# Attention: the causal mask of the row maxima inside their score products, and the value products in two runs

### What is the reference?

```python
scores = jnp.einsum('bgrqd,bgkd->bgrqk', qg, k) * SCALE
causal = jnp.triu(jnp.ones((s, s), dtype=bool), k=1)
scores = jnp.where(causal, jnp.finfo(scores.dtype).min, scores)
attn = jax.nn.softmax(scores, axis=-1)
out = jnp.einsum('bgrqk,bgkd->bgrqd', attn, v)
```

### What was edited?

The mask was added by a second product (identity times a 128x128 matrix of 0 and -1e30) into the diagonal block of each maxima product. Now q and k have 26 more rows below row 98 that hold factors whose product is the mask; the columns left of the diagonal block go through 96 rows, and the diagonal block goes through all 124. Rows 96 and 97 of k stay at -1 and those of q are cleared when a unit is loaded, until its maxima come. The value products of key blocks 0 and 1 run behind the fifth exponential piece, those of blocks 2 and 3 behind the tenth.

```diff
+LEVELS, LEVEL_STEP = 5, 25
+MASK_ROWS = -(-P // LEVELS)
+TOP_ROW = 6 * HD
+MASKED = TOP_ROW + 2 + MASK_ROWS
...
+    level, group = np.arange(P) % LEVELS, np.arange(P) // LEVELS
+    row = np.arange(MASK_ROWS)[:, None]
+    query_mask = np.where(row == group, np.float32(2.0) ** (-LEVEL_STEP * level.astype(np.float32)), 0)
+    key_mask = -np.where(row <= group, np.float32(2.0) ** (
+        LEVEL_STEP * np.where(row == group, level, LEVELS).astype(np.float32)), 0)
...
-    TURN_AT, WEIGH_AT = 5, {9: (0, 1, 2, 3)}
+    TURN_AT, WEIGH_AT = 5, {4: (0, 1), 9: (2, 3)}
...
+                def clear_tops(j):
+                    sp.dma_start(q[j][TOP_ROW:TOP_ROW + 2, :, :], query_mask[0:2, :, :]).then_inc(loaded[j], 16)
...
                         load(u + 3, (j + 3) % 4)
+                        clear_tops((j + 3) % 4)
...
                     if n == 0 and half == 0:
-                        pe.wait_ge(loaded[j], (u - j) * 24 + 96)
+                        if isinstance(u, int) and u < 4:
+                            pe.wait_ge(masks_in[j], 32)
+                        pe.wait_ge(loaded[j], (u - j) * 28 + 96)
...
                     for head, qb, at in sweeps[n][half]:
-                        width = (qb + 1) * P
-                        pe.matmul(bank[:, at:at + width], q[j][0:96, head, qb * P:(qb + 1) * P], k[j][0:96, 0:width],
-                                  start=True, stop=False)
-                        last = pe.matmul(bank[:, at + width - P:at + width], ident16[:, :], causal16[:, :],
-                                         start=False, stop=True)
+                        width = qb * P
+                        if qb:
+                            pe.matmul(bank[:, at:at + width], q[j][0:TOP_ROW, head, qb * P:(qb + 1) * P],
+                                      k[j][0:TOP_ROW, 0:width], start=True, stop=True)
+                        last = pe.matmul(bank[:, at + width:at + width + P],
+                                         q[j][0:MASKED, head, qb * P:(qb + 1) * P],
+                                         k[j][0:MASKED, width:width + P], start=True, stop=True)
...
+                for j in range(4):
+                    act.dma_start(q[j][TOP_ROW:MASKED, :, :], query_mask).then_inc(masks_in[j], 16)
+                    act.dma_start(k[j][TOP_ROW:MASKED, :], key_mask).then_inc(masks_in[j], 16)
```

More of the change, by code:

```diff
@@ L55, in host_constants @@
     q, k = np.arange(P)[:, None], np.arange(P)[None, :]
+    level, group = np.arange(P) % LEVELS, np.arange(P) // LEVELS
[3 more added lines that the diff above has]
+        LEVEL_STEP * np.where(row == group, level, LEVELS).astype(np.float32)), 0)
+    query_mask = np.concatenate([np.zeros((2, P)), query_mask]).astype(np.float32)
+    key_mask = np.concatenate([np.full((2, P), -1), key_mask]).astype(np.float32)
+    bf16_bits = lambda a: (np.ascontiguousarray(a).view(np.uint32) >> 16).astype(np.uint16)
     inv = np.float32(1.0) / np.float32(10000.0) ** (np.arange(0, HD, 2, dtype=np.float32) / np.float32(HD))
@@ L64, in host_constants @@
         "c_mix": np.ascontiguousarray(mix),
-        "c_causal": np.where(k > q, np.float32(-1e30), np.float32(0)).astype(np.float32),
+        "c_query_mask": np.tile(bf16_bits(query_mask), (1, GR * TB)).reshape(2 + MASK_ROWS, GR, S),
+        "c_key_mask": np.tile(bf16_bits(key_mask), (1, TB)),
         "c_rope": np.ascontiguousarray(rope.astype(np.float32)),
@@ L1267, in attention @@
     out = net.head_rows()
+    query_mask, key_mask = net.dram["c_query_mask"].bitcast(BF16), net.dram["c_key_mask"].bitcast(BF16)
     order = [("A", 0), ("B", 0), ("A", 1), ("B", 1), ("C", 0), ("A", 2), ("B", 2), ("A", 3), ("B", 3), ("C", 2)]
@@ L1285, in attention @@
         probs = [sb(f"probs{j}", [P, UN, S]) for j in range(2)]
-        ident16 = sb("ident16", [P, P], BF16)
-        causal16 = sb("causal16", [P, P], BF16)
         top = [sb(f"top{j}", [P, GR, TB]) for j in range(2)]
@@ L1296, in attention @@
         ps_top = ps_o[0:GR * TB, 0, :]
-        const_ready = sem("const_ready")
         v_const = sem("v_const")
+        masks_in = [sem(f"masks_in{j}") for j in range(4)]
         loaded = [sem(f"loaded{j}") for j in range(4)]
@@ L1335, in put_tops @@
                     for a in range(2):
-                        sp.dma_start(q[j][6 * HD + a:6 * HD + a + 1, :, :], top_rows[j % 2][:, a, :]
+                        sp.dma_start(q[j][TOP_ROW + a:TOP_ROW + a + 1, :, :], top_rows[j % 2][:, a, :]
                                      ).then_inc(tops_in[j], 16)
@@ L1352, in _ @@
                     load(u + 3, (u + 3) % 4)
+                    clear_tops((u + 3) % 4)
                     put_tops(u + 1, (u + 1) % 4, u < 3)
@@ L1361, in _ @@
             def _(pool):
-                pool.wait_ge(v_const, 12)
+                pool.wait_ge(v_const, 8)
                 def keep_causal(block, columns):
@@ L1388, in _ @@
             def _(pe):
-                pe.wait_ge(const_ready, 2)
-                pe.wait_ge(v_const, 12)
+                pe.wait_ge(v_const, 8)
                 def max_bank(u, j, n, half, first):
                     if n == 0 and half == 0:
-                        pe.wait_ge(loaded[j], (u - j) * 24 + 96)
+                        if isinstance(u, int) and u < 4:
+                            pe.wait_ge(masks_in[j], 32)
+                        pe.wait_ge(loaded[j], (u - j) * 28 + 96)
                     if half == 0 and not (first and n < 2):
@@ L1418, in exp_unit @@
                         width = (TB - kb) * P
-                        last = pe.matmul(bank[:, at:at + width], k[j][0:98, kb * P:(kb + 1) * P],
-                                         q[j][0:98, head, kb * P:S], start=True, stop=True)
+                        last = pe.matmul(bank[:, at:at + width], k[j][0:TOP_ROW + 2, kb * P:(kb + 1) * P],
+                                         q[j][0:TOP_ROW + 2, head, kb * P:S], start=True, stop=True)
                     last.then_inc(t_scored, 1)
@@ L1525, in _ @@
                 for j in range(4):
-                    dve.memset(k[j][96:98, :], -1.0).then_inc(v_const, 1)
                     dve.memset(v[j][:, :, :], 0.0).then_inc(v_const, 1)
-                dve.wait_ge(v_const, 8)
+                dve.wait_ge(v_const, 4)
                 for j in range(4):
                     dve.memset(v[j][:, :, HD:HD + 1], 1.0).then_inc(v_const, 1)
-                dve.tensor_copy(ident16[:, :], net.ident[:, :]).then_inc(const_ready, 1)
-                weights.wait(dve)
-                dve.tensor_copy(causal16[:, :], weights.causal[:, :]).then_inc(const_ready, 1)
                 def reduce(u, j, n, first):
@@ L1612, in out_weights @@
     ahead.w_in = ahead.tile("w_in", [P, KC, C], source.rearrange("(k p) c -> p k c", p=P))
-    ahead.causal = ahead.tile("causal", [P, P], net.dram["c_causal"])
     return ahead
```

### What did one profiled run look like?

One profiled execution on the slowest core, in us unless ns is written; L12 is line 12 of the kernel. 1 busy time (PEld: TensorE's weight loads), 2 busy tenths in 40 slices (PEclk: granted clock), 3 DMA queues, 4 the chain that ended last, 5 costly groups with the idle time before them and its releaser, 6 DMA issues. The chain is left out here.

```text
span 2271.4 us, 43839 instructions
## 1 busy us (share of the span) xinstructions
PE 2016.1 (89%) x15328; PEld 1624.8 (72%) x15328; DVE 1617.3 (71%) x3064; ACT 1286.5 (57%) x2255; POOL 712.3 (31%) x689
## 2 busy tenths in 40 slices
PE   6969776999987999999997658999984799999997
PEld 5858633566656788899997325666572699999997
DVE  3867766888837776756664778888757777777775
ACT  3434443777753443355654545777731488888885
POOL 2323200323310000068876001332300255555553
PEclk8989997999998999999999778999996899999999
DMA  4000034222204100066564442222115377777773
GB/s 131 1 0 0 0 82 114 59 57 62 61 8 149 51 29 19 11 115 119 114 86 64 133 117 64 62 60 55 36 51 162 125 229 226 227 217 212 227 227 84
DMA packets 176887, 218.59 MB, mean 96 GB/s; under 512 B 34169, under 2 KB 152610, under 8 KB 176354
## 3 DMA queue, kind: packets, MB, share of 16 engines
q1 hardware_dynamic: 146402, 175.19, 25.1%
q0 software_dynamic: 30336, 41.44, 11.1%
HBM read 161.25 MB, written 54.79 MB: 95 GB/s over the span
## 5 line engine op out<-in xcount | busy, mean ns | idle before, releaser
L1502 ACT ACTIVATE L_attn_probs<-L_attn_ps_t 128x512 f32<-128x512 f32 x640 | 359.7, 597 | 76.3 <-PE L_attn_ps_t L1419 67.8
L1401 PE MATMUL L_attn_ps_m<-L_attn_k,L_attn_q 96*128 96x512 bf16 (+3 forms) x1024 | 275.2, 310 | 29.5 <-DMA L_attn_k<-L_k_parts 27.4
L1366 POOL TENSOR_SCALAR_AFFINE_SELECT L_attn_probs<-L_attn_probs 128x512 f32<-128x512 f32 x256 | 153.7, 637 | 410.3 <-ACT L_attn_probs L1502 410.3
L1419 PE MATMUL L_attn_ps_t<-L_attn_q,L_attn_k 98*128 98x512 bf16 (+3 forms) x1024 | 247.0, 303 | 5.6 <-ACT L_attn_probs L1502 4.3
L2685 POOL DMA_INDIRECT out<-L_experts_result,L_moe_give x78 | 161.4, 2069 | 208.3 <-DVE L_experts_result L2857 196.4
L1403 PE MATMUL L_attn_ps_m<-L_attn_causal,L_attn_ident 128*128 128x128 bf16 x1024 | 198.0, 225 | 0.0
L2703 PE MATMUL L_experts_ps_y<-L_experts_w_high,L_experts_hT_low 128*128 128x256 f32 x624 | 179.6, 288 | 0.0
L2703 PE MATMUL L_experts_ps_h<-L_experts_xT_high,L_experts_w_low 128*128 128x256 f32 x624 | 177.7, 285 | 0.0
L2704 PE MATMUL L_experts_ps_h<-L_experts_xT_high,L_experts_w_high 128*128 128x256 f32 x624 | 177.5, 284 | 0.0
L2705 PE MATMUL L_experts_ps_h<-L_experts_xT_low,L_experts_w_high 128*128 128x256 f32 x624 | 177.5, 284 | 0.0
L2705 PE MATMUL L_experts_ps_y<-L_experts_w_low,L_experts_hT_high 128*128 128x256 f32 x624 | 176.4, 283 | 0.0
(11 more groups left out here) (456 smaller groups left out, 6069.9 us busy)
## 6 DMA issues: line engine op xcount, KB each, us to landing
L_staged_w<-L_ffn_w SPq DMA_DIRECT2D x78, 1024.0 KB, 6.6
L_attn_q<-L_q_parts SPq DMA_DIRECT2D x64, 192.0 KB
L_attn_q<-L_q_parts SPq DMA_DIRECT2D x64, 128.0 KB
L_moe_rows<-L_wo_normed SPq DMA_DIRECT2D x16, 512.0 KB, 2.9
L_q_parts<-L_qkv_q_parts SPq DMA_DIRECT2D x32, 192.0 KB, 3.0
L_q_parts<-L_qkv_parts SPq DMA_DIRECT2D x32, 192.0 KB, 3.3
load_rows<-x SPq DMA_DIRECT2D x8, 512.0 KB, 7.1
L_attn_q<-L_q_parts SPq DMA_DIRECT2D x64, 64.0 KB
```

The lines of the kernel that those rows point to most:

```text
L1366: return pool.affine_select(out=block, in_=block, compare_op=ALU.is_ge, fill=0.0, base=0, pattern=columns, channel_multiplier=-1)
L1401: pe.matmul(bank[:, at:at + width], q[j][0:96, head, qb * P:(qb + 1) * P], k[j][0:96, 0:width], start=True, stop=False)
L1419: last = pe.matmul(bank[:, at:at + width], k[j][0:98, kb * P:(kb + 1) * P], q[j][0:98, head, kb * P:S], start=True, stop=True)
L1502: act.activation(probs[j % 2][:, place[unit], :], ps_t[:, n % 2, :], ACT.Exp, scale=scale).then_inc(exped, 1)
```

### How long did it take before?

| what | value |
|---|---|
| time, median of 3 | 2272.53 us (2270.7 to 2276.84) |
| the profiled execution, its span | 2271.4 us |
| TensorE busy | 2016.1 us (89%) |
| VectorE busy | 1617.3 us (71%) |
| ScalarE busy | 1286.5 us (57%) |
| L1401, products for the maxima, x1024 | 275.2 us, mean 310 ns |
| L1403, mask added to them, x1024 | 198.0 us, mean 225 ns |
| L1419, products for the exponentials, x1024 | 247.0 us, mean 303 ns |
| L1443, products with the values, x2048 | 151.1 us, mean 436 ns |
| L1502, exponentials, x640 | 359.7 us, mean 597 ns |
| L1543, one form of the reductions, x128 | 156.2 us, mean 1221 ns |

### Faster or slower?

The kernel now needs 3.1% more time.

The changed kernel takes 2342.31 us (median; 2339.59 to 2346.69) against 2271.89 us in the same comparison: ratio 1.0306, 95% interval 1.029 to 1.0322, so 70 us or 3.1% slower. The profiled execution has a span of 2344.9 us against 2271.4 us.

What follows compares the result with a forecast made beforehand. TensorE, busy 60.00 of 60 us, would need about 7.5 us per unit, but VectorE's reductions make it about 9.1, 0.65 more. 58 units give 38 us, less some 4 us for units without maxima: 2307 us, 2284 to 2325.

Steps and rivals of the forecast that it cites:

- The mechanism: First run between the third sweep's halves: third reduction starts at 3.85 us instead of 2.39, VectorE idles 1.45 us.
- The gain in TensorE work: Masking inside the contraction takes 16 products of 128 columns, each worth 0.055 us, out of a unit: 0.9 us.
- the sum: Over the whole kernel: 58 units at 0.65 us more give 38 us; units without maxima give some 4 us back.
- the units without maxima: In these units the exponentials gain from the split, giving some 4 us back.
- From the last reduction to the next first one: At the unit's end: the turn needs the last reduction's end, then 0.95 to 1.0 us to the next first reduction.
- own gap: VectorE idle ahead of the third reduction, which waits for the sweep's second half behind the first run: 1.45 us.
- own slack: Time from VectorE's last reduction, 511.83, to the next unit's turn of the maxima, about 512.5: 0.65 us.
- The second layer: Attention units there got no separate price: all 58 units were taken at 0.65 us more, about 9.1 us each.
- The masks loaded ahead: Mask loads ahead of the units, with one more small transfer per unit, were held off the path; no time given.
- The other side: VectorE's gap mostly absorbed, freed columns and shorter second run: unit 7.9 us, kernel about 2242 us; faster given 0.14.

### Why the direction was right and the size too small

The forecast was 2307 us (range 2284 to 2325), slower; the kernel took 2342.31 us. The main cause of the slowdown is the split of the value products. With the value products back in one run and the new mask kept, the kernel took 2253.63 us; with the split alone it took 2355.69 us; the kernel before beside both took 2273.59 us.

**The mechanism held.** TensorE issues its products in one order. The first run of value products was put between the two halves of the third sweep of maxima products, so VectorE's third reduction waits for it: it starts 3.93 us after the first one (forecast 3.85, before 2.39), behind a gap of 1.50 us (forecast 1.45). The reductions from there to the end take 4.3 us as before, and the turn of the maxima at the head of the next unit waits for the last of them; TensorE stood idle for 1.01 us there. Before, VectorE had finished 0.65 to 0.7 us ahead of that turn; this slack was used up, and the excess went into every unit. With only one key block in the first run, the gap fell by 0.65 us and so did the unit. The Trainium skill's page "PSUM — Partial Sum Buffer", section "Engine vs sequencer instructions", says that matmuls start and complete in program order and that VectorE's queue is strictly first in, first out; the trace agrees, with the third reduction held for 1.50 us by a run that it does not read, and the normalising behind it late as well.

**A run behind the tenth piece hides work; one in the middle exposes it.** At the end of a unit VectorE still has its last two reductions (0.95 and 0.42 us) to do, and nothing of the next unit can start before they end. The 2.3 us of value products stood exactly there. Moving 1.5 us of them to the middle left the turn with too little in front of it.

**The gain in TensorE work was real, but smaller than its sum.** Forecast: 16 products fewer, 0.9 us of TensorE per unit. With the mask alone the unit fell from 8.46 to 8.04 us, so 0.4 us; the rest became short waits of TensorE's weight loads for VectorE and ScalarE inside the unit (5.1 us in a stretch of 60 us, 1.6 before). On top of the split the mask is worth 13 us (2355.69 to 2342.31), as fewer products stand ahead of the third reduction. That a 128-column product costs 0.06 us is read from the starts of four in a row after the change, 503.49, 503.55, 503.61 and 503.67 us. The Trainium skill's page "TensorE: Matmul & The Clock Gate", section "Back-to-back issue gap", gives about 81 ns for such a stream of loads and products; the trace shows 60 ns, and the measurement decides.

**The step that failed is the sum: 58 units of one price, 0.65 us, less 4 us for the units without maxima.** It gave 34 us; the medians differ by 70 and the two profiled executions, which are taken apart here, by 73.5. (The units without maxima are the last two of a layer, which have no further unit's row maxima to prepare.) The units cost 55.8 us instead of 38, the units without maxima lost 7.8 us instead of gaining 4, and 9.2 us lie at the starts of the attention stages, where the forecast had nothing. Four terms were mis-sized or put at nothing:

- From the last reduction to the next first one. Forecast: the turn at once, and 0.95 to 1.0 us from there. Measured: 0.13 us to the turn (508.23 to 508.36) and 1.09 us more (to 509.45). Together with 0.08 us in the third reduction's start, the first layer's unit became 9.34 us and not 9.1: 0.88 us more than before instead of 0.65. The trace of the kernel before already had the larger figure, 1.08 us from the turn (504.04) to the first reduction (505.12), and the end of the reductions 0.70 us ahead of the next turn:

```profile
504.04 0.28 PE L1428 MATMUL L_attn_ps_o<-ident,L_attn_top 128*16 128x128 f32 x1
...
511.39 0.41 DVE L1546 TENSOR_REDUCE L_attn_top<-L_attn_ps_m 128x2 f32<-128x256 f32 x1
...
512.50 0.28 PE L1428 MATMUL L_attn_ps_o<-ident,L_attn_top 128*16 128x128 f32 x1
```

  The forecast's own gap of 1.45 us less its own slack of 0.65 us would have given 0.80 us per unit, nearer than the 0.65 us that it used.
- The second layer was priced like the first. Its normalising has one more VectorE instruction, the product with the gates, and from the third to the fourth reduction it takes 2.23 us where the first layer takes 1.88. The timeline of the kernel after, second layer:

```profile
1540.26 1.23 DVE L1568 TENSOR_REDUCE L_attn_top<-L_attn_ps_m 128x4 f32<-128x1024 f32 x1 [1.50 <-PE L_attn_ps_m L1423]
...
1541.80 0.17 DVE L1591 TENSOR_TENSOR L_attn_inv<-L_attn_inv,L_gates 128x16 f32<-128x16 f32 x1
1542.15 0.42 DVE L1594 TENSOR_TENSOR L_moe_x_channels<-L_attn_ps_o,L_attn_inv 128x256 f32 x1 [0.18 <-DVE L_attn_inv L1591]
1542.49 1.22 DVE L1563 TENSOR_REDUCE L_attn_top<-L_attn_ps_m 128x2 f32<-128x1024 f32 x1
```

  Its own 0.17 us and the 0.18 us wait for its result make up this 0.35 us, of which 0.32 us show in the unit (9.66 us). Before, both layers had 8.46 us, since the slack ahead of the turn hid it (VectorE's idle time ahead of the cast was 0.97 us in the first layer and 0.68 us in the second). With the mask alone the units were 8.04 and 8.09 us; with the split alone, 9.67 and 9.95 us. 29 units of 0.32 us are 9 us of the miss.
- The units without maxima gained nothing. From the last cast to the last copy of the outputs, the first layer took 23.0 us (667.13 to 690.18) and the second 23.2 us (1701.09 to 1724.25), instead of 18.9 in both; up to the first normalised row of the next stage the first layer took 46.5 us (667.13 to 713.65) instead of 43.0. Forecast 4 us back, measured 3.5 and 4.3 us lost. With the mask alone both layers took 18.9 us, so this is the split's too. The timeline and the windows of the kernel after, first of these units, and the last value products of the layer:

```profile
669.62 3.05 PE L1464 MATMUL L_attn_ps_v<-L_attn_probs,L_attn_v 128*32 128x512 f32 x16
...
673.03 2.83 ACT L1523 ACTIVATE L_attn_probs<-L_attn_ps_t 128x512 f32<-128x512 f32 x5 [2.71 <-PE L_attn_ps_t L1440]
...
686.12 3.98 PE L1464 MATMUL L_attn_ps_v<-L_attn_probs,L_attn_v 128*32 128x512 f32 x32 [1.09 <-POOL L_attn_probs L1384]
```

```profile
669.60:673.00 3.40, 3.40 (x20) 0.92 (x20) 0.00 (x0) 0.60 (x1) 0.00 (x0) 0.59 0.01 1
686.12:690.10 3.98, 3.98 (x32) 1.23 (x32) 0.00 (x0) 0.00 (x0) 0.00 (x0) 0.58 0.00 0
```

  The last value products of the layer in the kernel before, timeline and windows:

```profile
656.14 2.36 PE L1443 MATMUL L_attn_ps_v<-L_attn_probs,L_attn_v 128*32 128x512 f32 x32
```

```profile
656.14:658.50 2.36, 2.36 (x33) 0.94 (x32) 0.68 (x2) 0.00 (x0) 0.00 (x0) 1.00 0.00 0
```

  The first run takes 3.05 us there instead of 1.71 because the granted clock was 0.59, mostly the lower of its two levels (1.2 of 2.4 GHz). In the next such unit it takes 1.71 us, and from copy to copy that unit has 7.66 us, against 7.69 before: no gain from the split without the dip either. The layer's last 32 value products took 3.98 us at a granted clock of 0.58, where before they took 2.36 us at 1.00. These two slow runs make up 3.0 of the first layer's 4.2 us, and much the same happened in the second (3.21 and 4.05 us). The rest lies in the last unit, whose exponentials stop for 1.37 us behind its first run, where before they ran on. With only one key block in the first run, neither of the two ran slowly in either layer, and the stretch took 19.2 us. So most of this loss is time at the lower clock; why the clock fell there is not shown.
- The masks loaded ahead were called off the path. From the first turn of its projection weights to the first cast, the second layer took 123.7 us (1282.2 to 1405.94) instead of 120.0. Other runs sort this out: 123.4 us with the mask alone, 120.4 us with the split alone. In the first layer TensorE's first product came 8.57 us after the first q load was issued (366.22 to 374.79), 8.36 us with the mask alone, 6.16 us with the split alone and 5.46 us before. So the start with masks costs 2 to 3 us per layer. The profile ends TensorE's wait there with a transfer of k (L_k_parts) and not with a mask's, which points to q and k arriving later beside the masks; no run separated the two.

The span's 73.5 us are thus: 22.0 and 33.8 us from first to last cast of the two layers, 3.5 and 4.3 us behind the last casts, 3.7 us at the second layer's start, and 5.5 us up to the first layer's first cast, of which 2.8 us had already passed when the q loads were issued, where nothing was changed; that part is left unexplained, and the kernel with the split alone has 3.1 us of it too. That makes 72.8 us; the other 0.7 us were not placed.

The other side, a gap mostly absorbed and 2242 us, did not come about: VectorE had nothing else that it could do in the gap, as its queue too is served in order.

### What carries over to other kernels?

Before moving a block of work in an in-order queue, follow every engine that this queue feeds, and see which handover the block now stands in front of: here an engine that was never the busiest got a 1.50 us hole per unit, and its last result heads the next unit. An engine's slack at the one point where the loop closes says how much of a hole is free (0.65 us here); beyond it the hole was paid in full here (a hole 0.65 us shorter made a unit 0.65 us shorter), and so was a small instruction that the slack used to hide. Here the long run cost least where the others still had to finish for the next round; two changes in one should be timed apart, as one half gained 20 us and the other lost 82 us alone.

### What did the runs show of the hardware that was not expected?

TensorE's granted clock dips in the changed kernel where it did not before, in single short stretches. (Near the start of the first attention stage both kernels run at the lower level, 0.50 from 385 to 390 us; this is about what follows.) The windows view of the kernel after, second layer:

```profile
1600.00:1610.00 10.00, 8.70 (x85) 4.81 (x86) 7.58 (x13) 6.53 (x12) 2.58 (x5) 1.00 0.21 51
1610.00:1620.00 10.00, 8.65 (x75) 4.33 (x73) 6.46 (x10) 5.19 (x10) 2.58 (x5) 0.83 0.18 51
1620.00:1630.00 10.00, 8.68 (x86) 4.72 (x84) 7.57 (x14) 6.22 (x12) 2.58 (x5) 1.00 0.19 51
```

The unit in the middle took 11.08 us, its neighbours 9.78 and 9.69, and the reduction behind its first run waited 2.76 us instead of 1.50. TensorE was busy 8.70 us of the 10 us ahead of the dip, where the kernel before kept it busy for all 10 us from 1600 to 1610 and showed 1.00. The dip in the first unit without maxima (0.59) also appears with the split alone (0.52 in the stretch from 679.2 to 682.5 us), behind score products that waited for ScalarE. Such waits alone do not bring it: the kernel before had them too (0.56 and 0.20 us in its first such unit) and showed 1.00 from 640 us to its last copy at 658.6 us. Why the clock fell is left open. Each of these dips cost about 1.4 us (11.08 against 9.7, and 3.05 against 1.71 for the run), and the one over the layer's last value products 1.6 us (3.98 against 2.36).
